# The last attention of an eight-phase network: normalised rows handed over in two portions, batches written out instead of looped

**Profile.** The page is one execution under the profiler, slowest core; times in us unless marked ns, Lnnn a source line. Parts: engine busy times, 40 slices in busy tenths (PEclk is TensorE's granted clock), DMA queues, the critical chain, the costliest instruction groups (busy, mean ns, idle before and its releaser), DMA issues. The chain is left out here.

```text
span 1205.0 us, 24534 instructions
## 1 busy us (share of the span) xinstructions
PE 906.0 (75%) x8536; PEld 600.1 (50%) x8537; DVE 738.5 (61%) x2422; ACT 583.5 (48%) x1429; POOL 510.8 (42%) x414
## 2 busy tenths in 40 slices
PE   2788824368898985888899999965293488885997
PEld 2333312235665663646466666645293245554564
DVE  1566678348888754763488888856011488884343
ACT  1566617348777762322577777730182144441110
POOL 1000015747666540010255555532535188894211
PEclk8899965569999996989799999985597599997999
DMA  4000000000000005090000000000211000001000
GB/s 107 1 1 1 1 1 1 0 10 2 2 1 0 1 2 144 17 292 9 10 11 20 11 11 11 3 2 1 85 37 45 17 1 1 0 2 51 9 10 18
DMA packets 39340, 28.54 MB, mean 24 GB/s; under 512 B 8497, under 2 KB 35010, under 8 KB 39234
## 3 DMA queue, kind: packets, MB, share of 16 engines
q1 hardware_dynamic: 37634, 25.06, 7.5%
q0 software_dynamic: 1024, 2.10, 0.6%
q10 hardware_dynamic: 576, 0.00, 0.0%
HBM read 22.04 MB, written 5.11 MB: 23 GB/s over the span
## 5 line engine op out<-in xcount | busy, mean ns | idle before, releaser
L2895 POOL TENSOR_TENSOR l2a_probs<-l2a_probs,l2a_inverse 128x1024 f32<-128x1024 f32 x64 | 121.2, 1893 | 104.3 <-DVE l2a_inverse L3030 104.3
L3005 ACT ACTIVATE l2a_probs<-l2a_masked,l2a_minus_max 128x256 f32<-128x256 f32 x256 | 126.8, 497 | 34.4 <-DVE l2a_minus_max L3052 34.1
L2385 POOL TENSOR_TENSOR l1a_probs<-l1a_probs,l1a_minus_max 128x512 f32<-128x512 f32 x96 | 97.6, 1040 | 59.5 <-DVE l1a_minus_max L2674 59.5
L2674 DVE CUSTOM_DVE_ANT_0 l1a_probs<-l1a_scores,l1a_mask 128x256 f32<-128x256 f32 x256 | 91.9, 420 | 14.6 <-PE l1a_scores L2460 10.4
L2952 PE MATMUL l2a_scores_even<-l2a_kT,l2a_qT 64*128 64x256 f32 x256 | 73.8, 410 | 8.1 <-DVE l2a_minus_max L3052 6.9
L3038 DVE STREAM_TRANSPOSE l2a_probsT<-l2a_probs 128x1024 f32<-128x1024 f32 x64 | 77.8, 1215 | 0.9 <-POOL l2a_probs L2895 0.9
L559 ACT ACTIVATE l0a_probs<-l0a_scores 128x1024 f32<-128x1024 f32 x64 | 62.3, 1021 | 32.6 <-PE l0a_scores L470 32.6
L1613 POOL TENSOR_TENSOR l3a_probs<-l3a_probs,l3a_inverse 128x1024 f32<-128x1024 f32 x32 | 75.5, 2361 | 0.1
L2952 PE MATMUL l2a_scores_odd<-l2a_kT,l2a_qT 64*128 64x256 f32 x256 | 73.9, 410 | 0.0
L2934 PE MATMUL l2a_out_sums<-l2a_probsT,l2a_values 32*64 32x256 f32 x2048 | 66.1, 394 | 5.0 <-DVE l2a_probsT L3038 5.0
L3052 DVE CUSTOM_DVE_ANT_0 l2a_masked<-l2a_scores_odd,l2a_mask 128x256 f32<-128x256 f32 x128 | 48.8, 417 | 33.6 <-PE l2a_scores_odd L2952 23.3
(11 more groups left out here) (359 smaller groups left out, 2223.0 us busy)
## 6 DMA issues: line engine op xcount, KB each, us to landing
route_w<-in_L_ffn_w SPq DMA_DIRECT2D x1, 2048.0 KB, 12.9
route_w<-in_L_ffn_w SPq DMA_DIRECT2D x4, 512.0 KB, 8.9
l2a_mask<-in_mask_BxSxS_ff SPq DMA_DIRECT2D x8, 256.0 KB, 2.7
route_slots_in<-route_zeros SPq DMA_DIRECT2D x1, 1472.0 KB, 7.8
route_slots_out<-l2r_y SPq DMA_DIRECT2D x23, 64.0 KB, 1.5
l1f_w_gate<-in_L_ffn_w SPq DMA_DIRECT2D x1, 1408.0 KB, 6.5
l1f_w_up<-in_L_ffn_w SPq DMA_DIRECT2D x1, 1408.0 KB, 10.8
l2r_rows<-route_slots_in SPq DMA_DIRECT2D x5, 256.0 KB, 4.3
```

Source lines behind the costliest of these rows:

```text
L2385: pool.tensor_tensor(rows, rows, minus_max[:, r % 2, 2 * s:2 * s + 2].unsqueeze(2).to_broadcast([P, 2, S]), ALU.subtract).then_inc(lowered, 1)
L2674: last = dve.tensor_tensor_reduce(out=probs[:, r % 2, j, i, :], in0=scores[:, j, i, :], in1=mask[:, par, q, :], scale=-1.0, scalar=LARGEST ...
L2895: pool.tensor_tensor(buf, buf, inverse[:, u % 4, :].unsqueeze(2).to_broadcast([P, G, S]), ALU.mult).then_inc(scaled, 1)
L3005: last = act.activation(probs[:, u % 4, j, :], masked[:, u % 2, j, :], ACT.Exp, scale=-1.0, bias=minus_max[:, u % 2, j:j + 1], accum_out=s ...
```

**Timings so far.**

| | us |
|---|---|
| median of 3 runs | 1208.75 |
| lowest and highest run | 1207.65, 1209.12 |
| the profiled execution's own time | 1206.73 |
| its span in the profile | 1205.0 |

**Reference program.**

```python
x = x + L3_xattn(layernorm(x), ctx_1024, ctx_1024, W_Q, W_K, W_V, W_O)

def L3_xattn(Q, K, V, W_Q, W_K, W_V, W_O):      # 8 heads of 16
    q, k, v = proj_split(Q, W_Q), proj_split(K, W_K), proj_split(V, W_V)
    scores = einsum('bhqd,bhkd->bhqk', q, k) / sqrt(16)
    attn = softmax(scores, axis=1)              # over the heads
    ctx = einsum('bhqk,bhkd->bqhd', attn, v).reshape(b, s, 128)
    return ctx @ W_O.T
```

**Patch.**

1. The layer norm runs in two portions: tiles 0 to 3 (batches 0 and 1) get their statistics, their power and their normalisation first, tiles 4 to 15 after them. The statistics of tiles 4 to 9 are issued ahead of the first portion's wait, those of tiles 10 to 15 behind its normalisation. GpSimd's power is two operations, of 4 and of 12 columns.
2. TensorE and ScalarE take the transposes and copies of group 0, then the front of batch 0 (step 0), then group 1, then step 1, then groups 2 and 3.
3. The loop over batches 2 to 5 is written out: all eight batches are straight code with constant waits and addresses.
4. The copy of the context to `ctx_now` goes; the projections read `sh.ctxT` in place.
5. The scaling of the very last slot (batch 7, slot 3) is done by VectorE rather than GpSimd.

```diff
-            for step in (2, 0, 1):
-                front(0, 0, True, step)
-            front(1, 1, False, 2)
-            one(0, 0, True, True)
-            one(1, 1, False, True)
-            with eng.Fori(1, NB // 2 - 1) as pair:
-                one(pair * 2, 0, False, True)
-                one(pair * 2 + 1, 1, False, True)
-            one(NB - 2, 0, False, True, False)
-            one(NB - 1, 1, False, False, False)
+            start()
+            for b in range(NB):
+                one(b, b % 2, b == 0, b + 1 < NB)
             finish(NB - 1, 1)
             tail(NB - 1, 1)
...
             pool.memset(values[:, :, :, :, :], 0.0).then_inc(padded, 1)
-            pool_rstd_all(pool, sh, moments, moments_done, rstd_done)
-
-            def front(b, par, first, step):
-                if step < 2:
-                    return
-                if later(b, 2):
-
-                    pool.wait_ge(front_filled, 2 * (b - 1))
-                pool.tensor_copy(ctx_now[:, par, :], sh.ctxT[:, bass.ds(b * S, S)]).then_inc(ctx_ready, 1)
+            for g, tiles in enumerate((slice(0, 4), slice(4, NT))):
+                pool.wait_ge(epsilon_added, g + 1)
+                pool.tensor_tensor(moments[:, tiles, 3:4], moments[:, tiles, 2:3],
+                                   sh.half[:, 0:1].unsqueeze(2).to_broadcast([P, tiles.stop - tiles.start, 1]), ALU.pow).then_inc(rstd_done, 1)
...
-            run(pool, front, unit, lambda b, par: share(b, par, U - 1), nothing)
+            run(nothing, nothing, unit, nothing, nothing)
...
         @block.tensor
         def _(pe):
 
-            for g in range(NT // 4):
+            def turn_rows(g):
...
-            pe.wait_ge(w_loaded, 64)
-            pe.wait_ge(x_copied, NT // 4)
+
+            def start():
+                turn_rows(0)
+                pe.wait_ge(w_loaded, 64)
+                front(0, 0, True, 0)
+                turn_rows(1)
+                front(0, 0, True, 1)
+                turn_rows(2)
+                turn_rows(3)
 
             def front(b, par, first, step):
                 if step == 0:
-                    pe.wait_ge(ctx_ready, b + 1)
+                    pe.wait_ge(x_copied, b // 2 + 1)
...
-                    pe.matmul(side[:, S:2 * S], wT[:, 1, :], ctx_now[:, par, :], start=True, stop=True).then_inc(front_filled, 1)
+                    pe.matmul(side[:, S:2 * S], wT[:, 1, :], sh.ctxT[:, S * b:S * (b + 1)], start=True, stop=True).then_inc(front_filled, 1)
...
             def value_products(b, par, u):
                 q, t = u // 2, u % 2
-                pe.wait_ge(shared, U * b + u + 1)
-                if t == 0 and later(b):
+                if b == NB - 1 and u == U - 1:
+
+                    pe.wait_ge(shared_last, 1)
+                else:
+                    pe.wait_ge(shared, U * b + u + 1)
+                if t == 0 and b:
 
                     pe.wait_ge(out_copied, QT * (b - 1) + q + 1)
+                elif t == 0:
+
+                    pe.wait_ge(x_copied, NT // 4)
...
         @block.scalar
...
+            def start():
+                copy_rows(0)
+                act.wait_ge(tiles_set, 1)
+                front(0, 0, True, 0)
+                copy_rows(1)
+                act.wait_ge(padded, 1)
+                front(0, 0, True, 1)
+                copy_rows(2)
+                copy_rows(3)
...
         @block.vector
...
-            dve_layernorm_all(dve, sh, xn, stats, moments, stats_done, moments_done, rstd_done, normed)
...
+            def start():
+                find_stats(range(4))
+                find_moments(0, 4)
+                find_stats(range(4, 10))
+                dve.wait_ge(rstd_done, 1)
+                normalise(range(4))
+                find_stats(range(10, NT))
+                find_moments(4, NT)
+                dve.wait_ge(rstd_done, 2)
+                normalise(range(4, NT))
...
-            run(dve, nothing, unit, lambda b, par: invert(b, par, U - 1), tail)
+            def finish(b, par):
+                invert(b, par, U - 1)
+                dve.wait_ge(inverted, U * (b + 1))
+                buf = probs[:, U - 1, :, :]
+                dve.tensor_tensor(buf, buf, inverse[:, (U - 1) % 2, :].unsqueeze(1).to_broadcast([P, H, P]), ALU.mult).then_inc(shared_last, 1)
+
+            run(start, nothing, unit, finish, tail)
```

More of the change, by code:

```diff
@@ L1523, in phase_head_softmax_attention @@
         xn = ph.sbuf("xn", [P, NT, D])
-        ctx_now = ph.sbuf("ctx_now", [P, 2, S])
         q_head = ph.sbuf("q_head", [P, 2, G, S])
@@ L1537, in phase_head_softmax_attention, with run, one @@
         side = ph.psum("side", [P, 512])
[L1538 to L1542, removed]
+        names = ["w_loaded", "padded", "tiles_set", "stats_done", "moments_done", "epsilon_added", "rstd_done",
+                 "normed", "x_turned", "x_copied", "front_filled", "front_copied", "scored", "exp_done",
+                 "max_ready", "lowered_ready", "paired", "totalled", "inverted", "shared", "shared_last", "summed", "out_copied", "tail_filled", "tail_copied"]
+        (w_loaded, padded, tiles_set, stats_done, moments_done, epsilon_added, rstd_done, normed, x_turned, x_copied, front_filled,
+         front_copied, scored, exp_done, max_ready, lowered_ready, paired, totalled, inverted, shared, shared_last, summed, out_copied,
          tail_filled, tail_copied) = [ph.sem(n) for n in names]
         block = ctx.enter_context(nc.Block())
-        def run(eng, front, unit, finish, tail):
-            def one(b, par, first, more, second=True):
+        def run(start, front, unit, finish, tail):
+            def one(b, par, first, more):
                 for u in range(U):
@@ L1553, in one @@
                         front(b + 1, 1 - par, False, u)
-                    if u == 2 and second:
-                        front(b + 2, par, False, 2)
                     if u == U - 1 and not first:
                         tail(b - 1, 1 - par)
-            for step in (2, 0, 1):
-                front(0, 0, True, step)
-            front(1, 1, False, 2)
-            one(0, 0, True, True)
-            one(1, 1, False, True)
-            with eng.Fori(1, NB // 2 - 1) as pair:
-                one(pair * 2, 0, False, True)
-                one(pair * 2 + 1, 1, False, True)
-            one(NB - 2, 0, False, True, False)
-            one(NB - 1, 1, False, False, False)
+            start()
+            for b in range(NB):
+                one(b, b % 2, b == 0, b + 1 < NB)
             finish(NB - 1, 1)
@@ L1643, in front @@
                         pe.wait_ge(tail_copied, b - 2)
-                    pe.matmul(side[:, 0:S], wT[:, 0, :], sh.xnT_all[:, bass.ds(b * S, S)], start=True, stop=True)
-                    pe.matmul(side[:, S:2 * S], wT[:, 1, :], ctx_now[:, par, :], start=True, stop=True).then_inc(front_filled, 1)
+                    pe.matmul(side[:, 0:S], wT[:, 0, :], sh.xnT_all[:, S * b:S * (b + 1)], start=True, stop=True)
+                    pe.matmul(side[:, S:2 * S], wT[:, 1, :], sh.ctxT[:, S * b:S * (b + 1)], start=True, stop=True).then_inc(front_filled, 1)
                 elif step == 1:
@@ L1649, in front @@
                     for t in range(QT):
-                        last = pe.matmul(side[:, D * t:D * (t + 1)], ctx_now[:, par, P * t:P * (t + 1)], wT[:, 2, :],
+                        last = pe.matmul(side[:, D * t:D * (t + 1)], sh.ctxT[:, S * b + P * t:S * b + P * (t + 1)], wT[:, 2, :],
                                          start=True, stop=True)
@@ L1702, in tail @@
                 pe.wait_ge(out_copied, QT * (b + 1))
-                pe.wait_ge(front_copied, 2 * (b + 3) if not isinstance(b, int) else 2 * min(b + 3, NB))
+                pe.wait_ge(front_copied, 2 * min(b + 3, NB))
                 for q in range(QT):
@@ L1709, in tail, with copy_rows @@
                 last.then_inc(tail_filled, 1)
-            run(pe, front, unit, finish, tail)
+            run(start, front, unit, finish, tail)
         @block.scalar
         def _(act):
-            for g in range(NT // 4):
+            def copy_rows(g):
                 act.wait_ge(x_turned, g + 1)
                 act.activation(sh.xnT_all[:, 4 * P * g:4 * P * (g + 1)], out_sums[g % 2][:, :], ACT.Copy).then_inc(x_copied, 1)
-            act.wait_ge(padded, 1)
-            act.wait_ge(tiles_set, 1)
+            def start():
[7 more added lines that the diff above has]
+                copy_rows(3)
             def front(b, par, first, step):
-                if step == 2:
-                    return
                 act.wait_ge(front_filled, 2 * b + step + 1)
@@ L1762, in finish @@
                 copy_out(b, par, 3)
-            run(act, front, unit, finish, nothing)
+            run(start, front, unit, finish, nothing)
         @block.vector
@@ L1768, in _, with find_stats, find_moments, normalise @@
             dve.tensor_reduce(in_tile[:, :], sh.head16[:, :].rearrange("p (j i) -> p i j", i=G), AX.X, ALU.add).then_inc(tiles_set, 1)
```

(21 more changed lines are left out.)

**Outcome.** The kernel needs nearly the same time, 0.49% less.

| | before | after |
|---|---|---|
| median of 20 runs each, us | 1206.13 | 1201.4 |
| lowest and highest run, us | 1200.36, 1209.7 | 1193.8, 1204.65 |
| ratio after/before, 95% interval | | 0.9951 [0.9934, 0.9968] |
| profiled execution's own time, us | 1206.73 | 1201.08 |
| its span, us | 1205.0 | 1199.2 |

The kernel became 0.49% faster: the means of the 20 runs, 1205.77 and 1199.88, lie 5.9 us apart, the medians 4.7. Both kernels scatter by 9 to 11 us from run to run, so the parts are read from the traces, and always from the start of the phase: VectorE's first operation in it (at 938.75 us before, at 939.42 after). The code ahead of the phase was not changed, and yet the phase began anywhere from 933.59 to 941.84 us in the eight traces.

The account below looks back on a forecast made before the run. The prediction took the phase as one dependent pipeline, bounded by when it starts and ends. Terms 3.4 (start) + 1.2 (loop) + 0.2 (copies) + 1.1 (end) = 5.9 us, so 1202.8 us, between 1199.0 and 1206.2.

Parts of the forecast that it names:

- the three places that were to give time: Start of the phase, loop over batches and last scaling, claimed to gain 3.4, 1.2 and 1.1 us.
- the context copies: GpSimd in each batch: idle over 1 us until ScalarE's exponential, so dropping a 0.4 us copy gains 0.2 us in all.
- The start: Normalisation to first scores: first four tiles normalised about 3 us earlier, scores at 955.1 instead of 958.49, 3.4 us gained.
- The strongest way to a slower kernel: TensorE's full clock one or two batches later, or straight code costly to fetch; some 4 us a batch, near 1211 us; slower 0.04.
- The other half of the warning: Straight code of four more batches has to be fetched at a price, some 4 us a batch, ending near 1211 us.
- The loop's term: Batches 2 to 5: 16.19 us each in the loop, 15.90 partly written out; four batches give back 1.2 us.
- The end: Last scaling: 2.34 us on GpSimd, 1.22 for a tile of that size on VectorE; 1.1 us gained.
- the middle: Batches between start and end: 1.2 us from the loop written out and 0.2 us from the context copies.

**Why the prediction was right.**

The prediction gave 1202.8 us, 5.9 us less than 1208.75, the median of the first three runs of the kernel before. Over 20 runs each the medians are 1206.13 and 1201.4 us, 4.7 us apart; the means are 5.9 us apart, and that is the 0.49% of the ratio. The forecast path was the right one: each of the three places that were to give time gave it, and one small term, the context copies, gave nothing. That the sum came out to the tenth is luck.

**The main cause.** The phase is one chain of dependent steps, and the change starts it earlier, runs its middle batches faster and ends it sooner. The two profiles have the phase at 158.35 us before and 152.42 after, 5.93 us less. A luckier clock of TensorE does not explain that: with matmuls added to both kernels that nobody reads, so that the granted clock was at the full level from about the first scores to the end of the phase, it took 155.47 us with the old order and 149.71 with the new, 5.76 us less, and the whole program 1201.86 and 1197.18 us, at the same mean clock of 0.888. Up to 1.1 of the 5.76 us may be clock ahead of the first scores, so the change is worth 4.7 to 5.8 us without the clock: 2.4 to 3.5 by the start, 1.1 by the batches, 1.2 by the end.

**The start: forecast 3.4 us.** The reasoning was that four tiles need a power of about 1 us rather than 2.95 for all sixteen, that batch 0 is projected while the other twelve tiles are prepared, and that these start later but have little behind them. The trace shows the steps so: the power takes 1.05 us, the first four tiles are normalised 2.9 us earlier in the phase, the other twelve from 10.65 us into it, where the forecast had them. From their end to the first scores it takes 1.5 us, where the forecast had 2.5, so the scores begin 15.33 us into the phase instead of the 16.35 forecast, and instead of 19.74 before. But the 4.4 us between 19.74 and 15.33 are not all the order's. When the old start was put back into the changed kernel, its clock rose in time and its first scores began at 17.68 us. That leaves 2.4 us for the order, which is less than forecast; the profile of the kernel before, from which the forecast was worked out, had its projection and first scores at the half clock (granted 0.50, the scores in 2.08 us). The first pair sum, GpSimd's first sum over pairs of heads, stands behind those scores. With the added matmuls it came 3.45 us earlier, of which up to 1.1 us may be clock. In the two profiles without them it came 5.36 us earlier, and 2.7 us of that were lost again in batch 0.

**The strongest way to a slower kernel did not come true as named, but the clock did cost time.** The prediction feared that TensorE's full clock comes one or two batches later, because its first work is thinner and broken by waits, at some 4 us a batch. It rose ahead of the first scores, earlier in the phase than in the profile before. It fell again behind pauses of 3.37 and 2.43 us in batch 0, and then the heads' sum, TensorE's part of the sum over the heads, took 1.92 us rather than 1.06 and the scores 2.08 rather than 1.13. With those two pauses filled by unread matmuls, the second pair sum of batch 1 came at 40.45 us into the phase instead of 42.51, and at 39.50 in the run with the clock held, which has fewer of them in the second pause. The price was some 2 to 3 us once. The first of these pauses does not belong to the new order: the old start had one of 3.38 us too when its clock had risen in time, and fell behind it. The other half of the warning, straight code that has to be fetched at a price, did not show: with the loop alone written out, the middle batches got faster, 15.90 us rather than 16.19.

**The batches: forecast 1.2 us for the loop and 0.2 us for the context copies.** The loop's term was right: 16.19 us a batch became 15.90, four times 0.29 us. Between batch 1 and the last pair sum the changed kernel gained 1.32 us; with the clock held it gained 1.13 from the first pair sum to the last. With the loop written out and the copies kept the batches also took 15.90 us, so the copies were worth nothing: GpSimd is idle for over 1 us a batch ahead of the pair sum of slot 2, waiting for ScalarE's exponential, and a copy less only lengthens its idle time (1.23 us there instead of 1.05). One place where the loop costs time can be seen on VectorE: from the start of the maximum to the start of the subtraction it is 1.35 us in the loop and 1.25 in straight code. Before (in the loop):

```profile
1008.21 1.21 DVE L1780 TENSOR_REDUCE l3a_largest<-l3a_scores 128x128 f32<-128x1024 f32 x1
1009.56 1.22 DVE L1785 TENSOR_TENSOR l3a_lowered<-l3a_scores,l3a_largest 128x1024 f32<-128x1024 f32 x1
```

After (straight code):

```profile
1005.98 1.21 DVE L1810 TENSOR_REDUCE l3a_largest<-l3a_scores 128x128 f32<-128x1024 f32 x1
1007.23 1.22 DVE L1815 TENSOR_TENSOR l3a_lowered<-l3a_scores,l3a_largest 128x1024 f32<-128x1024 f32 x1
```

Both operations last as long; the step between them, which in the loop waits for semaphores at values worked out from the loop's register, is 0.1 us longer. It is so in each of the four slots of a batch. Whether the wait is the reason, and which such steps make up the 0.29 us, was not tried.

**The end: forecast 1.1 us.** GpSimd's 2.34 us became 1.23 on VectorE, and with the clock held the time from the last pair sum to the end fell from 8.80 to 7.62 us, 1.18 less. The two profiles without the added matmuls show 2.08 us: 0.90 more, because the last projection ran at the half clock before (2.08 us) and at the full clock after (1.16). That part does not belong to the change. Profiles of other kernels with the same last scaling on VectorE had it at 1.71 and at 2.08 us.

**What offset what.** In the two profiles the start kept 2.53 us rather than 3.4, the middle gave 1.32 rather than 1.4, and the end 2.08 rather than 1.1: 5.93 against 5.9. In the first term the clock gave 3.0 us at the first pair sum and took 2.8 back by batch 1, and to the last it gave 0.9, so the agreement to the tenth is chance. Without the clock the terms are 2.4 to 3.5, 1.1 and 1.2 us. The two sides timed alone agree with the sum as well: with the new start alone the kernel's ratio was 0.9979 [0.9958, 1.0], with all but the start 0.9972 [0.9952, 0.9991], and together 0.9951.

**What to carry to other kernels.**

Where a phase is a chain of dependent steps, preparing only the first batch's share ahead of the rest can bring the whole chain forward, even when the rest itself ends later: here the normalisation ended 1.7 us later in the phase and the first scores came 2.4 us earlier than in a run with the old start and a like clock. An operation removed from an engine that then waits anyway gives nothing; look at what ends its wait. Compare two profiles of a change of half a per cent from the start of the phase, and read each TensorE operation's duration before you credit the change with a difference: the same operation at the other clock level is worth as much as a term of the sum (0.92 us in the last projection, where the new scaling gained 1.2).

**What was not expected of the hardware.**

TensorE's clock differed from one execution to the next. Among 25 runs of the kernel before the mean granted clock went from 0.871 to 0.885; the six at 0.871 or 0.872 took 1208.95 to 1210.01 us, and the fastest, 1201.86 us, was at 0.885. In the traces it differs at places where TensorE has the same operations, in kernels that differ elsewhere. The old start had its first scores at 2.08 us in two profiles and at 1.13 in a third; the last projection, with the same scaling ahead of it, took 1.16, 1.71 and 2.08 us in three profiles. The rows show the clock falling behind pauses of 3.37 and 2.43 us and, at the end of the phase before, behind pauses of 1.75 and 0.50 us in a stretch of 2.5 us in which TensorE was busy for 0.65. What decides it was not found. The Trainium skill, TensorE: Matmul & The Clock Gate, Part 1, says that "the default state is throttled, and activity releases the throttle", and that the number of slow matmuls at a kernel's start varies from run to run. These traces show such a variation some 950 us into the program, by the 2.08 and 1.13 us at one place.
